# Shared part of the first expert layer in another order, a bias awaited later, wider filling products

**Trace summary.** One profiled execution on the slowest core, in us unless ns is written; L12 is line 12 of the kernel. 1 busy time (PEld: TensorE's weight loads), 2 busy tenths in 40 slices (PEclk: granted clock), 3 DMA queues, 4 the chain that ended last, 5 costly groups with the idle time before them and its releaser, 6 DMA issues.

```text
span 945.7 us, 23490 instructions
## 1 busy us (share of the span) xinstructions
PE 819.7 (87%) x8610; PEld 612.4 (65%) x8611; DVE 606.4 (64%) x1397; ACT 382.2 (40%) x750; POOL 237.2 (25%) x203
## 2 busy tenths in 40 slices
PE   5997998877997999999889999984559999999992
PEld 3654655543556788876445666663339999999991
DVE  3544776549653667666865888777966655556651
ACT  3423556343221222233314666664325444444440
POOL 0012000100012777760030000020034444444531
PEclk9996999989999999999995999995769999999997
DMA  8966312215333333329525311158232333333334
GB/s 267 105 76 90 114 36 69 89 47 171 116 101 118 102 99 100 100 89 233 79 39 71 81 53 41 47 213 325 91 123 50 72 72 73 68 67 67 73 64 111
DMA packets 72974, 94.68 MB, mean 100 GB/s; under 512 B 14320, under 2 KB 58224, under 8 KB 72880
## 3 DMA queue, kind: packets, MB, share of 16 engines
q1 hardware_dynamic: 57088, 62.17, 27.4%
q0 software_dynamic: 13872, 29.24, 12.2%
q10 hardware_dynamic: 1952, 2.39, 0.8%
HBM read 63.09 MB, written 19.92 MB: 88 GB/s over the span
## 4 chain that ended last, share of the span: by engine, by line
PE 65%; DVE 18%; issue 6%; ACT 4%; DMA 3%; POOL 2%; DVEq 0%; POOLq 0%; ACTq 0%; SPq 0%
PE bank L918 16%; PE bank L931 13%; PE bank L701 5%; DVE arena L1659 4%; PE bank L722 3%; PE bank L670 3%; PE bank L837 3%; PE bank L533 2%; PE bank L562 2%; PE bank L903 2%; DVE neg_max L1370 2%; PE bank L519 2%; PE bank L688 2%; PE bank L824 2%; PE bank L827 2%
## 5 line engine op out<-in xcount | busy, mean ns | idle before, releaser
L918 PE MATMUL bank<-arena 128*128 128x128 f16 x3024 | 302.8, 220 | 2.0 <-issue 2.0
L931 PE MATMUL bank<-arena 128*128 x1224 | 281.3, 273 | 4.5 <-DVE arena L1672 2.7
L918 PEld LDWEIGHTS bank<-arena 128*128 x3024 | 264.5, 98 | 19.0 <-issue 3.3
L1815 POOL DMA_INDIRECT arena<-xn_d,get_i x87 | 93.8, 1078 | 208.4 <-DVE arena L1659 101.2
L1235 ACT ACTIVATE arena<-bank,arena 128x128 f32<-128x128 f32 x312 | 85.8, 378 | 126.3 <-DMA arena<-in_exp_b 77.8
L1370 DVE TENSOR_REDUCE neg_max<-bank 128x2 f32<-128x512 f32 (+1 forms) x180 | 117.6, 684 | 26.8 <-PE bank L670 26.2
L931 PEld LDWEIGHTS bank<-arena 128*128 128x128 f16 x1224 | 119.5, 98 | 14.8 <-issue 11.0
L1107 ACT ACTIVATE arena<-bank 128x1024 f32<-128x1024 f32 x96 | 96.5, 1026 | 15.5 <-PE bank L688 15.1
L1825 POOL DMA_INDIRECT sum_d<-arena,put_i x39 | 63.3, 1623 | 110.6 <-DVE arena L1685 96.3
L1672 DVE TENSOR_TENSOR arena<-arena 128x512 f16<-128x512 f32 (+1 forms) x126 | 74.6, 592 | 4.3
L519 PE MATMUL bank<-consts 128*128 128x384 f32 (+2 forms) x132 | 47.8, 499 | 26.5 <-DVE slot L1569 18.0
(11 more groups left out here) (187 smaller groups left out, 1147.0 us busy)
## 6 DMA issues: line engine op xcount, KB each, us to landing
arena<-arena SPq DMA_DIRECT2D x96, 128.0 KB, 5.2
arena<-in_exp_up SPq DMA_DIRECT2D x16, 512.0 KB, 3.7
arena<-in_exp_dn SPq DMA_DIRECT2D x6, 1024.0 KB, 5.7
arena<-in_exp_up SPq DMA_DIRECT2D x5, 1024.0 KB, 5.8
arena<-in_exp_b SPq DMA_DIRECT2D x39, 128.0 KB, 3.3
arena<-in_ctxT SPq DMA_DIRECT2D x8, 512.0 KB, 7.0
arena<-in_exp_dn SPq DMA_DIRECT2D x16, 256.0 KB, 4.0
xn_d<-arena POOLq DMA_DIRECT2D x8, 512.0 KB, 5.9
```

The lines of the kernel that those rows point to most:

```text
L918: last = mm(upP[u][:, m // (UB // 2), m % (UB // 2) * P:(m % (UB // 2) + 1) * P], weights(e, 0, w, k * UPW[l] + m * P, P), rowsT[u][x][:, ...
L931: last = mm(yP[u], hidT[u][x][:, k], weights(e, 1, w, k * D, D), start=n == 0, stop=n == n_second - 1)
L1815: pool.indirect_dma_start(rows[i % 2], None, xn_d[l], bass.IndirectOffsetOnAxis(ap=get_i[:, i:i + 1], axis=0)).then_inc(s["rows_in"][i % 2 ...
```

**Timings so far.**

| what | us |
|---|---|
| median of 3 runs | 944.87 (940.73 to 947.44) |
| the profiled execution's own time | 947.89 |
| its span | 945.7 |
| TensorE busy | 819.7 (87%) |
| VectorE busy | 606.4 (64%) |
| ScalarE busy | 382.2 (40%) |
| GpSimd busy | 237.2 (25%) |
| TensorE busy in the stretch 175 to 295 us | 99.94 of 120 |
| VectorE and ScalarE busy in that stretch | 67.68 and 36.57 of 120 |

**Task.**

```python
x = x + attention0(layernorm(x), ctx)                    # plus output bias
n = layernorm(x)
top2 of n @ router_w.T  -> experts of each token, gates = sigmoid(top values)
moe    = sum over the two experts of gate * (silu(n @ G_e) * (n @ U_e)) @ D_e
shared = (silu(n @ shared_gate_w.T) * (n @ shared_up_w.T)) @ shared_down_w.T
x = x + moe + shared
x = x + attention1(layernorm(x), ctx)
x = x + moe1(layernorm(x))                               # 8 experts, top 2
```

**Modification.** Shared part, TensorE: within `route`, the turning of the next chunk comes before the up products of chunk 0; after it, the first up product of the next chunk comes before the down products of a chunk, and the other three after them; `invert` moves behind the down products of chunk 2. ScalarE: one list gives after which Silu which weight piece is cut, and the gates' sigmoid comes after two pieces. VectorE: the hidden products and low halves have new places in the routing work, and the large comparison in `inverse` is made in two halves. VectorE waits for the attention's bias additions in step 1, before its first addition to `x_res`, instead of before all steps. The unread products between the first maxima get 256 columns instead of 128, and step 0 gets one after each score product.

```diff
...
                     if l and m >= 2:
                         if m == 2:
                             pe.wait_ge(s["v_ready"], NC)
-                        keep_running(spare, 5 if m == 2 else 1, 3 * P if m == 2 else P)
+                        keep_running(spare, 5 if m == 2 else 1, 3 * P if m == 2 else 2 * P)
                     after(pe, s["max_read"], m - 1)
                     for hh in range(HM):
                         h = m * HM + hh
...
                             if l == 0 and m == 2:
                                 keep_running(spare, 5, 3 * P)
                             elif m:
-                                keep_running(spare, 1, P)
+                                keep_running(spare, 1, 2 * P)
                         after(pe, s["max_read"], i * NM + m - 1)
                         for hh in range(HM):
                             h = m * HM + hh
...
                         scores(i, p)
                         if left > 1:
                             maxima(i + 2, SPREAD[l][p], SPREAD[l][p + 1])
+                        if first:
+                            keep_running(attP, 1, 2 * P)
                         if p == 0 and isinstance(i, int) and 13 <= i < 13 + (1 if l else FIRST0):
                             keep_running(spare, 2, 2 * P)
                         if p == 0 and not first:
...
 
                 for c in range(NC):
                     score(c, c % 2)
+                    if c + 1 < NC:
+                        turn_normal(l, c + 1)
                     if l == 0:
                         shared_up(0, c)
-                    if c + 1 < NC:
-                        turn_normal(l, c + 1)
 
             def dispatch(l):
                 s, E = B[l], NE[l]
...
                 route(l)
                 if l == 0:
                     for c in range(NC):
+                        if c + 1 < NC:
+                            shared_up(c + 1, 0)
                         if c == 0:
                             dispatch(0)
-                        for m in range(SHB if c else 0):
-                            shared_up(c, m)
+                        shared_down(c, c % 2)
                         if c == NC - 2:
                             invert(0)
-                        shared_down(c, c % 2)
+                        for m in range(1, SHB if c + 1 < NC else 0):
+                            shared_up(c + 1, m)
                 else:
                     dispatch(1)
                     invert(1)
...
                 after(act, sh["hid"], c * SHB + m - 1)
                 fn(sh_act[:, (m % 2) * 512:(m % 2 + 1) * 512], sgP[m % 2], ACT.Silu).then_inc(sh["act"], 1)
 
-            def shared(c, u):
-                for m in range(SHB):
-                    if c or m == SHB - 1:
-                        shared_gate(c, m)
-                    q = c * SHB + m + FIRST0
-                    if q >= PIECES:
-                        continue
-                    if ORDER[0][q] == 10:
-                        act.wait_ge(B[0]["xn_kept"], NC * 16)
-                    if ORDER[0][q] == INV_AT[0] // PCOL[0]:
-                        act.wait_ge(once["cnt_mm"], INVERTED[0])
-                    cut_high(0, q)
+            def shared():
+
+                behind = {2: [2, 3], 3: [4], 4: [5], 6: [6], 7: [7], 8: [8, 9], 10: [10], 12: [11, 12], 13: [13], 14: [14], 15: [15]}
+                for g in range(2, NC * SHB):
+                    if g > 2:
+                        shared_gate(g // SHB, g % SHB)
+                    for q in behind.get(g, []):
+                        if ORDER[0][q] == 10:
+                            act.wait_ge(B[0]["xn_kept"], NC * 16)
+                        if ORDER[0][q] == INV_AT[0] // PCOL[0]:
+                            act.wait_ge(once["cnt_mm"], INVERTED[0])
+                        cut_high(0, q)
+                    if g == 2:
+                        make_gates(0)
 
             def cut_high(l, q):
 
...
                 project(l)
                 attend(l)
                 route(l)
-                make_gates(l)
-                if l == 0:
-                    in_chunks(shared)
+                if l == 0:
+                    shared()
                     experts0()
                 else:
+                    make_gates(1)
                     cut_all_high1(EARLY1, PIECES)
                     experts1()
             for u in range(2):
...
                         divide(i - 1)
                     if left > 1:
                         maxima(i + 2, u, SPREAD[l][1], SPREAD[l][2 * KW + 1])
+                    if isinstance(i, int) and i == 1:
+                        dve.wait_ge(s["bo_added"], NC)
                     if not first:
                         add(i - 1)
                     if left > 1:
...
                     last.then_inc(s["xn_ready"], 1)
 
                 maxima(1, 1, 0, NM)
-                dve.wait_ge(s["bo_added"], NC)
                 in_all_pairs(dve, T, step, 2)
                 add(T - 1)
                 measure(stats[:, 2], T - 2)
...
                     if l:
                         if c < EARLY1 - 1:
                             cut_low(1, c + 1)
-                    elif c > 1:
-                        shared_hidden(0, c - 2)
+                    elif c:
+                        shared_hidden(0, c - 1)
                     dve.wait_ge(s["r_mm"], c + 1)
                     v.tensor_tensor(logits[:, ds(c * TC, TC), 0:E], rP[u][:, 0:TC * E].rearrange("p (t e) -> p t e", t=TC),
                                     router_b[:, 0:E].rearrange("p (o e) -> p o e", o=1).to_broadcast([P, TC, E]),
...
 
 
                 if l == 0:
-                    shared_hidden(0, 2)
+                    cut_low(0, 2)
+                    cut_low(0, 3)
                     shared_hidden(0, 3)
-                    cut_low(0, FIRST0)
-                    cut_low(0, FIRST0 + 1)
-                    cut_low(0, FIRST0 + 2)
+                    cut_low(0, 4)
+                    shared_hidden(1, 0)
                 else:
                     cut_low(1, 4)
                 dve.wait_ge(once["cnt_mm"], COUNTED[l])
...
                 run, other = src, dst
 
                 if l == 0:
-                    cut_low(0, FIRST0 + 3)
+                    cut_low(0, 5)
                 else:
                     cut_low(1, 5)
                 chain.then(v.tensor_tensor(over[:, 0:E], run[:, T - 1].rearrange("p (e o) -> p e o", o=1).to_broadcast([P, E, 16]),
...
 
                 if l == 0:
                     shared_add(0)
-                    shared_hidden(1, 0)
-                    cut_low(0, FIRST0 + 4)
                 else:
                     cut_low(1, 6)
                 chain.then(v.tensor_tensor(le[:, 0:S, 0:E], end[:, 0:E].rearrange("p (o e) -> p o e", o=1).to_broadcast([P, S, E]),
...
 
                 if l == 0:
                     shared_hidden(1, 1)
-                    cut_low(0, FIRST0 + 5)
+                    cut_low(0, 6)
+                    shared_hidden(1, 2)
+                    cut_low(0, 7)
+                    shared_hidden(1, 3)
                 else:
                     cut_low(1, 7)
                 chain.then(v.tensor_tensor(base[:, 0:E], end[:, 0:E], tiles_e[:, 0:E], ALU.subtract))
...
                 flat = slot[:].rearrange("p i t -> p (i t)")
                 v.tensor_scalar(tile_col[:, 0], flat, 7, None, ALU.logical_shift_right)
                 chain.then(v.tensor_scalar(tile_col[:, 1], flat, P - 1, None, ALU.bitwise_and))
-                if l == 0:
-                    shared_hidden(1, 2)
-                    cut_low(0, FIRST0 + 6)
-                    shared_hidden(1, 3)
-                    cut_low(0, FIRST0 + 7)
+                of_slot = lambda k, m, lo=0, hi=n: tile_col[:, k, lo:hi].rearrange("p (i o) -> p i o", o=1).to_broadcast([P, hi - lo, m])
+
+                def columns(lo, hi):
+                    v.tensor_tensor(inv_col[l][:, lo:hi], iota_b[:].rearrange("p (o b) -> p o b", o=1).to_broadcast([P, hi - lo, P]),
+                                    of_slot(1, P, lo, hi), ALU.is_equal)
+
+                if l == 0:
+                    shared_hidden(2, 0)
+                    cut_low(0, 8)
+                    cut_low(0, 9)
                     shared_add(1)
+                    columns(0, n // 2)
+                    shared_hidden(2, 1)
+                    columns(n // 2, n)
+                    shared_hidden(2, 2)
+                    cut_low(0, 10)
+                    shared_hidden(2, 3)
                 else:
                     cut_low(1, 8)
-                of_slot = lambda k, m: tile_col[:, k].rearrange("p (i o) -> p i o", o=1).to_broadcast([P, n, m])
-                v.tensor_tensor(inv_col[l], iota_b[:].rearrange("p (o b) -> p o b", o=1).to_broadcast([P, n, P]), of_slot(1, P), ALU.is_equal)
-                if l == 0:
-                    shared_hidden(2, 0)
-                    cut_low(0, FIRST0 + 8)
+                    columns(0, n)
```

(15 more changed lines are left out.)

**Predicted.** In both changed stretches the tensor engine was taken to wait for the vector engine rather than being full. From 944.9 us, less 5.5 (bias wait), 2.5 (clock), 16 (shared part) and 1 (wider products): 920 us, range 911 to 932.

**After the run.** New time over old: 0.966, so faster.

The changed kernel takes 914.54 us (median of 10 runs, 911.61 to 917.87) against 946.1 us of the kernel before timed beside it: a ratio of 0.966, 95% interval 0.9629 to 0.9692, or 31.6 us less. The span of the profiled execution fell from 945.7 to 914.6 us.

The account below looks back on a forecast made before the run.

Parts of the forecast that it names:

- The wait for the bias additions: Start of first layer's attention: VectorE's 5.88 us wait for GpSimd's four bias additions vanishes, -5.5 us.
- clock term: Start of first layer's attention: with TensorE fed, part of 5 us lost to the halved clock returns, 2.5 us.
- The shared part: First layer, 175 to 291 us: new order shortens 116 us to 95; of these 21 us, 16 kept.
- The clock as a part of the shared gain: Shared part: clock of 0.76 follows the standing; 92 us of tensor work counted at full clock; no separate size.
- The way in which it could have ended slower: Routing: early hidden products make VectorE wait 2 to 3 us each for eight; 950 us; slower by over 1%: 0.03.
- The second layer's wider products: Second layer's first maxima: wider filling products just fit under a 0.69 us maximum; a kept clock may give 1 us.

Follow-up runs that it names:

- the last two experiments: Changed kernel, next up products behind down products again: 937.7 us; kernel before, six unread products ahead of down products of chunks 0 and 1: 945.54 us.

**Why the prediction was right in its direction and range, and which of its terms were off.**

The forecast was 920 us with a range of 911 to 932; 914.54 us was measured, 31.6 us less than before where 25 were forecast.

**The main cause.** In the first layer's routing and shared part TensorE used to stand and wait for VectorE and ran at a lower clock behind the longest wait (0.76 from 235 to 245 us). From the first turned tile after attention to the first turned expert rows it took 124.3 us before and takes 99.8 us now: 24.5 of the 31 us. Of these, 16.2 us are idle time of TensorE that is gone, and 8.3 us are the same products run at a mean granted clock of 1.00 instead of 0.95. What brings it is one block of up products of the next chunk placed ahead of the down products, together with hidden products placed early on VectorE. With only that one block put behind the down products again, the stretch took 124.4 us and the kernel 937.7 us: the whole gain was gone. With TensorE's new order and VectorE's old one it took 117.6 us, with VectorE's and ScalarE's new order and TensorE's old one 130.3 us. The gain is not a sum of two parts. The early hidden products free the banks for TensorE, and the block in hand keeps the routing chain on VectorE from standing behind them. What part of VectorE's and ScalarE's new order does this, the hidden products, the places of the weight halves or the large comparison in two parts, was not taken apart.

**The wait for the bias additions: right, its clock term too large.** It was said that VectorE's 5.88 us of waiting for GpSimd would vanish since the first user of the result comes later, for 5.5 us, and that a kept clock would give 2.5 more. Together 6.4 us came (first turned tile at 161.9 instead of 168.3 us), 1.6 less than forecast. With the wait put back alone that tile stood at 168.2 us and the kernel took 921.36 us, with a ratio to before of 0.975 against 0.966 for the full change. The two causes are tied here as well: with the products narrow and the wait moved, 3.6 us were gained (164.7 us); wide products with the wait in place gained 0.1. The clock term is the one that was mis-sized: VectorE's first operation behind the wait came 5.2 us earlier (71.47 instead of 76.65 us), with wide and with narrow products alike, and behind it another 1.2 us came with the wide ones, where 2.5 were forecast; with the narrow ones 1.6 of the 5.2 were lost again.

**The shared part: mechanism right, size too small.** A schedule worked out from the durations of before gave 21 us, and 16 were kept as caution, because VectorE serves routing, weights and hidden products in one fixed order. Measured were 24.5, so the term is 8.5 us short: 5 by the discount, and 3.5 by the schedule itself. The standing time was misread as well. Of the 11.7 us ahead of the down products most was said to lie in one block at 225 to 235 us, but that wait is 4.96 us, and one of 4.59 us stands ahead of chunk 0. After the change TensorE stood 0.8 us ahead of all down products, and not at all ahead of the up and router products. A further 5.9 us hang on the turning ahead of the up products: the kernels without the block in hand took 124.4 us with it and 130.3 us without it, one trace each.

**The clock as a part of the shared gain: right, as far as the traces show.** The prediction named the low clock behind the standing time and counted TensorE's work at its full clock. With six unread products in each of the two longest waits of the kernel before, the clock stayed at its full 2.4 GHz from 200 to 290 us. The down products of chunk 1, which lie on the chain that ended last, took 7.17 instead of 9.88 us and ended 1.1 us earlier though they began 1.6 us later. Those of chunk 0, which don't lie on it, also grew shorter by 1.5 us, and that was lost in waits for VectorE. The stretch took 123.4 instead of 124.3 us, since a transfer of expert weights on the same chain took 5.53 instead of 3.81 us, and the kernel 945.54 us, ratio 0.998 (0.9932 to 1.0028). So a full clock alone, with VectorE's waits in place, gained 0.9 us in the stretch, or 2.6 without the slower transfer, which is an estimate from these two transfer times. With the change TensorE is idle for only 2.6 of the 99.8 us, so its 8.3 us of shorter busy time are part of the gain.

**The way in which it could have ended slower: real, and held off by the change itself.** It was named that hidden products ahead of the routing chain could make VectorE wait for up products, 2 to 3 us each for eight of them. With the block in hand taken away, VectorE stood 10.72 us in front of the first hidden product of chunk 1, and the whole gain of the shared part was gone. The copy of the counts, whose own products had ended at 189.4 us, started only at 205.06 us, directly behind it. The Trainium skill's "TensorE: Matmul & The Clock Gate" has VectorE's queue as strict FIFO (the table at its head); this trace agrees, since the copy doesn't need the hidden product and yet came after it.

**The second layer's wider products: the cost was left out, the gain is seen in the clock, the sum is not settled.** They were said to fit under VectorE's maximum of 0.69 us and to give 1 us by the clock. They don't fit: the products for the first maxima took 12.3 us from first to last in all four traces with 256 columns and 11.2 to 11.3 in the four with 128. What follows, up to the first output projection, ran at a higher clock with the wide ones, here before and after the change (stretch, length, busy PE, PEld, DVE, ACT, POOL, clock, DMA, GB/s):

```profile
486.60:515.20 28.60, 25.83 (x236) 14.69 (x235) 16.72 (x28) 9.98 (x11) 5.17 (x3) 0.60 0.57 82
460.50:489.60 29.10, 26.70 (x243) 14.04 (x243) 16.17 (x28) 10.02 (x11) 4.16 (x2) 0.77 0.46 68
```

That stretch took 23.8 to 29.1 us at a mean clock of 0.77 to 1.00 in the four traces with wide products, and 27.8 to 31.3 us at 0.53 to 0.63 in the four with narrow ones. Both stretches together are 39.1 us in the mean with wide products and 40.2 with narrow ones, with a spread of 5.3 and 3.5 us inside the groups, so a gain of 1 us fits and isn't shown. With all unread products narrow again the kernel took 916.61 us with a ratio of 0.9664, the same as the full change within the interval.

**What was not forecast.** The first layer's experts took 136.7 us from the first turned rows to the last product, against 131.3 before, and the second layer's router products 14.0 against 18.5 us from first to last. The granted clock in these stretches differed, here the experts before and after, then the router products before and after (same columns):

```profile
292.60:423.90 131.30, 120.04 (x1535) 103.15 (x1536) 87.97 (x239) 38.24 (x97) 91.82 (x94) 0.99 0.33 108
261.70:398.40 136.70, 123.40 (x1536) 106.12 (x1536) 87.94 (x239) 38.17 (x97) 91.40 (x94) 0.95 0.32 104
628.50:647.00 18.50, 17.77 (x101) 16.48 (x100) 13.14 (x55) 9.84 (x8) 5.03 (x7) 0.70 1.02 392
602.50:616.50 14.00, 12.77 (x100) 11.41 (x99) 13.05 (x55) 9.84 (x8) 5.03 (x7) 1.00 1.03 387
```

Of the experts' 5.4 us, 3.4 are busy time of TensorE and 2.0 idle time; of the router's 4.5 us all is busy time. Over the eight traces length and clock go together in both places. The experts took 130.4 to 131.4 us at 0.99 (three traces), 133.6 to 134.7 at 0.96 to 0.97 (four) and 136.7 at 0.95; the router products 18.3 and 18.5 us at 0.70, 15.9 at 0.85, 15.2 at 0.89 and 14.0 to 14.1 at 1.00 (four). The router's code is not the reason: the kernel that only filled the waits has the router code of before and took 14.0 us. Why the clock falls in one trace and not in another stays open; the two differences cancel within a microsecond here.

**What to carry to other kernels.**

Where two engines feed each other in fixed program order, move both ends together: give the producer one independent block of work ahead of each point at which it must wait, and place the consumer's step just behind that block. Either move alone may gain little or lose, as here (6.7 gained, 6.0 lost, 24.5 together). A wait belongs at the first instruction that uses the result, and time lost to a low clock counts where the slow products lie on the chain that ended last, and not where they end in a wait.

**What the runs showed that was not expected.**

- Full clock with little gain: the windows from 200 to 290 us of the kernel with filled waits stand at 1.00, and it gained 0.9 us in the stretch. Of two blocks that ran faster, one passed its 2.71 us on and one lost its 1.5 us in waits, and a weight transfer that was 1.7 us longer took most of the rest.
- The largest differences outside the changed part, 5.4 and 4.5 us, lie in program parts that the change leaves alone, and go with TensorE's granted clock.
- At the start of the first layer's attention the two remedies need each other. Wide unread products gained 0.1 us while the 5.9 us wait stood, and 2.8 us once it was gone; without them the clock stood at 0.50 from 75 to 85 us, one of its two levels (1.2 GHz of 2.4). The Trainium skill's "TensorE: Matmul & The Clock Gate", "Part 1: The HAM clock gate", names the same two levels, and the windows agree.
- The same kernel varies more than many of the effects studied: the kernel before ran from 940.86 to 958.32 us over 19 runs beside the last two experiments, so effects of one or two microseconds were read from the traces, stretch by stretch, one trace for each kernel.
